# One-value adapter id spread by a matmul, a later issue of x1, and the last plane in two halves

**Profiler page.** How to read it: one execution, slowest core, us unless ns; L and a number is a source line. 1 busy time by engine, 2 the same in 40 slices (tenths; PEclk the granted TensorE clock), 3 DMA queues, 4 the chain that set the end, 5 groups by cost and what they waited for, 6 DMA issues and landing times.

```text
span 289.5 us, 3796 instructions; the slowest of 8 cores (283.0 to 289.5 us)
## 1 busy us (share of the span) xinstructions
PE 276.5 (96%) x1310; PEld 215.9 (75%) x1310; DVE 160.8 (56%) x740; ACT 107.1 (37%) x192; POOL 44.2 (15%) x55
## 2 busy tenths in 40 slices
PE   7795999999999999999999999999899999989995
PEld 7573888888888888888888778887898965355672
DVE  0337728644333018215008400687799999998875
ACT  1328528172241055213038512154727612614200
POOL 4232522112212111132111000000000000324000
PEclk9997999999999999999999999999999999999999
DMA  2889996332232224212322000000960792195407
GB/s 74 222 255 319 262 308 264 102 118 72 78 131 83 72 80 142 72 72 92 128 72 72 0 2 0 0 2 1 314 125 0 185 208 48 17 209 161 197 19 271
DMA packets 9875, 35.10 MB, mean 121 GB/s; under 512 B 1664, under 2 KB 1792, under 8 KB 8960
## 3 DMA queue, kind: packets, MB, share of 16 engines
q0 software_dynamic: 5200, 18.88, 21.4%
q1 hardware_dynamic: 4656, 15.99, 19.5%
HBM read 26.47 MB, written 4.19 MB: 106 GB/s over the span
## 4 chain that ended last, share of the span: by engine, by line
PE 88%; DMA 7%; DVE 2%; ACT 2%; issue 1%; POOL 0%; DVEq 0%
PE acc L975 57%; PE turn_ps L1065 5%; PE turn_ps L1085 4%; PE turn_ps L1095 3%; DMA w_raw<-wt,row_of 3%; DMA w_raw<-wt,first_row 2%; PE acc L1159 2%; PE acc L1143 2%; PE acc L1154 1%; PE acc L1095 1%; PE acc L1105 1%; PE acc L1005 1%; DMA ids_sb<-ids 1%; PE logit_ps L1119 1%; PE logit_ps L1011 1%; PE logit_ps L1014 1%
## 5 line engine op out<-in xcount | busy, mean ns | idle before, releaser
L975 PE MATMUL acc<-x_hi,w_hi 128*128 128x512 f32 x176 | 69.4, 394 | 3.3 <-DVE x_lo L652 3.3
L666 DVE TENSOR_TENSOR w_lo<-w_raw,w_hi 128x1024 fp32r<-128x1024 f32 x31 | 37.5, 1223 | 58.8 <-ACT w_hi L392 58.5
L975 PE MATMUL acc<-x_hi,w_lo 128*128 128x512 f32 x176 | 69.0, 392 | 0.0
L975 PE MATMUL acc<-x_lo,w_hi 128*128 128x512 f32 x176 | 69.0, 392 | 0.0
L337 POOL DMA_INDIRECT w_raw<-wt,row_of x31 | 34.1, 1100 | 111.4 <-PE acc L975 92.5
L975 PEld LDWEIGHTS acc<-x_hi,w_hi 128*128 128x128 f32 x176 | 33.4, 190 | 11.4 <-issue 3.7
L392 ACT ACTIVATE w_hi<-w_raw 128x1024 fp32r<-128x1024 f32 x31 | 32.1, 1052 | 19.5 <-DMA w_raw<-wt,row_of 19.5
L975 PEld LDWEIGHTS acc<-x_lo,w_hi 128*128 128x128 f32 x176 | 33.5, 190 | 7.1
L975 PEld LDWEIGHTS acc<-x_hi,w_lo 128*128 128x128 f32 x176 | 33.3, 189 | 7.2
L975 PE MATMUL acc<-w_hi,x_hi 128*128 128x512 f32 x64 | 25.6, 399 | 0.0
L975 PE MATMUL acc<-w_hi,x_lo 128*128 128x512 f32 x64 | 25.0, 390 | 0.0
(11 more groups left out here) (187 smaller groups left out, 367.2 us busy)
## 6 DMA issues: line engine op xcount, KB each, us to landing
x_raw<-xt SPq DMA_DIRECT2D x8, 512.0 KB, 6.9
grouped<-cond_rows SPq DMA_DIRECT2D x12, 256.0 KB, 6.0
planes<-xr SPq DMA_DIRECT2D x2, 1024.0 KB, 7.0
planes<-xr POOLq DMA_DIRECT2D x4, 512.0 KB, 7.7
out<-planes SPq DMA_DIRECT2D x4, 512.0 KB, 3.1
out<-planes SPq DMA_DIRECT2D x8, 256.0 KB, 2.0
wb_raw<-wb SPq DMA_DIRECT2D x1, 1024.0 KB, 11.1
grouped<-cond_last SPq DMA_DIRECT2D x4, 256.0 KB, 10.6
```

Of the source, the lines that this page charges most:

```text
L666: tt(w_lo[:, slot, :, :], w_raw[:, slot, :].rearrange("p (k c) -> p k c", k=UNIT_CHUNKS), w_hi[:, slot, :, :].bitcast(F32), ALU.subtract). ...
L975: mm = nc.tensor.matmul(acc[part][:], halves[a][:, cut], whole[b], start=(chunk == 0 and m == 0), stop=(chunk == CHUNKS - 1 and m == 2))
```

**Old kernel.**

- median of three runs: 288.13 us
- the three runs: 287.51, 288.13, 332.26 us
- the profiled execution, its own time: 291.28 us
- its span (slowest core, 2): 289.5 us
- spans of cores 0 to 7: 285.3, 286.2, 289.5, 283.0, 283.2, 285.1, 284.0, 284.5 us
- busy on core 2: PE 276.5 (96%), DVE 160.8 (56%), ACT 107.1 (37%), POOL 44.2 (15%)

**Task.**

```python
w = weight[adapter_ids]
c = einsum('bsi,boi->bso', x, w)                     # the adapter's projection
c_norm = c * rsqrt(mean(c * c, -1) + RMS_EPS)
H_res  = sinkhorn_log((c_norm @ W_res.T).reshape(B, T, 4, 4) + H_res_base)   # 50 iterations
H_pre  = softmax(c_norm @ W_pre.T + H_pre_base)
H_post = softmax(c_norm @ W_post.T + H_post_base)
H_res  = (1 - g) * I + g * H_res                     # g = sigmoid(gate)
s = c.reshape(B, T, 4, 512)                          # four streams
y = einsum('btnc,btn->btc', s, H_pre) @ W_branch
out = x + (einsum('btij,btjc->btic', H_res, s) + einsum('btc,btn->btnc', y, H_post)).reshape(B, T, 2048)
```

**Patch.**

- The id is loaded as one value into one partition. VectorE makes it a float, TensorE multiplies a row of 128 ones (made by GpSimd) by it, and so puts it into column 0 of a PSUM bank in all partitions; the two tables of row numbers read it there.
- x1 is issued when the first part of the first unit's weights is in, instead of when x0 is in.
- The unread transposes are 34 in one piece instead of 40 and 6, and stand behind the new matmul.
- The last of the late planes is added in two halves of 256 columns, and each half is stored by its own DMA.

```diff
-WARM_UP, WARM_AGAIN = 40, 6
+WARM_UP = 34
...
+        one_row = over("one_row", [1, P], F32, place + C * 4)
+        id_value = over("id_value", [1, 1], F32, place + 2 * C * 4)
...
-        ids_sb = sb("ids_sb", [P, 1], I32)
+        ids_sb = sb("ids_sb", [1, 1], I32)
...
         def _(sp):
-            sp.dma_start(ids_sb[:], ids.to_broadcast([P, 1])).then_inc(ids_in, 16)
+            sp.dma_start(ids_sb[:], ids).then_inc(ids_in, 16)
             sp.wait_ge(ids_in, 16)
             for u in range(PASS_UNITS):
                 if u == 1:
-                    sp.wait_ge(x_in[0], 16)
+                    sp.wait_ge(first_w_in, 16)
...
-            for k, n in enumerate(LATE):
+            for k, n in enumerate(LATE[:-1]):
                 sp.wait_ge(added_out, k + 1)
                 sp.dma_start(out[n // 2, :, n % 2 * C:(n % 2 + 1) * C], planes[:, n, :]
                              ).then_inc(stored, 16)
-            sp.wait_ge(stored, (GROUP_PLANES // 2 + GROUP_PLANES) * 16)
+            n = LATE[-1]
+            for half in range(2):
+                cols = slice(half * C // 2, (half + 1) * C // 2)
+                sp.wait_ge(added_out, len(LATE) + half)
+                sp.dma_start(out[n // 2, :, n % 2 * C + cols.start:n % 2 * C + cols.stop],
+                             planes[:, n, cols]).then_inc(stored, 16)
+            sp.wait_ge(stored, (GROUP_PLANES // 2 + GROUP_PLANES + 1) * 16)
...
+            nc.gpsimd.memset(one_row[:], 1.0).then_inc(row_made, 1)
             nc.gpsimd.memset(ident[:], 0.0).then_inc(ident_zero, 1)
...
-                tt(planes[:, n, :], mix_bank[(k + 1) % len(mix_bank)][:], planes[:, n, :], ALU.add
-                   ).then_inc(added_out, 1)
+                cuts = [0, C // 2, C] if k == len(LATE) - 1 else [0, C]
+                for a, b in zip(cuts, cuts[1:]):
+                    tt(planes[:, n, a:b], mix_bank[(k + 1) % len(mix_bank)][:, a:b],
+                       planes[:, n, a:b], ALU.add).then_inc(added_out, 1)
...
             dve.wait_ge(ids_in, 16)
+            nc.vector.tensor_copy(id_value[:], ids_sb[:]).then_inc(id_ready, 1)
+            dve.wait_ge(id_spread, 1)
             dve.wait_ge(rows_ready, 2)
             nc.vector.scalar_tensor_tensor(
-                out=first_row[:], in0=ids_sb[:].to_broadcast([P, UNIT_CHUNKS]),
+                out=first_row[:], in0=turn_ps[1][:, 0:1].to_broadcast([P, UNIT_CHUNKS]),
...
-                out=row_of[:], in0=ids_sb[:].to_broadcast([P, UNITS]), scalar=float(UNITS * P),
+                out=row_of[:], in0=turn_ps[1][:, 0:1].to_broadcast([P, UNITS]), scalar=float(UNITS * P),
...
+            pe.wait_ge(row_made, 1)
+            pe.wait_ge(id_ready, 1)
+            nc.tensor.matmul(turn_ps[1][:, 0:1], one_row[:], id_value[:], start=True, stop=True
+                             ).then_inc(id_spread, 1)
             pe.wait_ge(ident_ready, 1)
             for _ in range(WARM_UP):
                 nc.tensor.transpose(turn_ps[0][:, 0:P], ident[:], ident[:])
-            pe.wait_ge(x_hi_ready, 1)
-            for _ in range(WARM_AGAIN):
-                nc.tensor.transpose(turn_ps[0][:, 0:P], ident[:], ident[:])
             first_unit()
```

More of the change, by code:

```diff
@@ L196, in build @@
         mix_bank = acc + [gather_ps] + turn_ps
+        row_made, id_ready, id_spread = sem("row_made"), sem("id_ready"), sem("id_spread")
         ids_in, rows_ready, row_of_ready = sem("ids_in"), sem("rows_ready"), sem("row_of_ready")
```

**After the run.** The edit cost 6.7% of the run time.

The changed kernel takes 308.23 us (median of ten runs, 306.73 to 326.67) against 289.25 us for the kernel before: a ratio of 1.0671, 95% interval 1.0601 to 1.0742. The prediction was 287.1 us.

A forecast was written before the change was run, and what follows sets the result against it. It took the head as bound by the id, then by TensorE (core 4) or transfers (core 2, the slowest). Gains of 0.7 + 0.2 + 0.1 = 1.0 us off 288.1 gave about 287.1 us, between 285.2 and 289.0.

The forecast's parts named there:

- The chain of work behind 30 us: The work after the first 30 us of the kernel; claimed to be untouched by the change, with no gain or loss counted.
- The tables of rows: Head: the one-value id brings the row tables, x0 and the first weights about 0.7 us earlier.
- x1 behind the first weights: Head: leaves the engines to the first weights for a time, perhaps 0.5 us for the first matmul; counted 0.2 us.
- The last plane in halves: End: the second half add ends with the whole or 0.1 us later, its store half as large; 0.1 us gained.
- The sum of 1.0 us: Whole kernel: 0.7 at the head, 0.2 for x1 and 0.1 at the end, taken off 288.1 us.
- the way to the other side: Head: TensorE idles before the first unit and its clock drops, or x1 is late; 2 us lost, 289.5 us.

**Why the prediction was wrong.**

The cause of the 19 us. The granted clock of TensorE, 1.00 before, is 0.81 from about 14 to 175 us. On one core that is 0.2625 instead of 0.2275 us a product, 21.3 us over 160 (an estimate from two pieces of 36 products). It strikes pairs of neighbouring cores (0 and 1, 2 and 3, ...), called fallen pairs here, and the slowest core sets the time. Shown most directly inside one execution of the changed kernel: of two cores with the same program and nearly the same DMA share (0.38 and 0.37), the one at 0.81 took 304.1 us and the one at 1.00 took 284.0.

The page "TensorE: Matmul & The Clock Gate" of the Trainium skill, in Part 1, has a peak-current limiter that takes the clock to 13/16, or 1.95 GHz, once a third core of a die runs dense matmuls. 13/16 is 0.8125, and the measured 0.81 agrees. That current is what sets it off here no run shows. Two of its statements differ from the traces, and the traces decide: it has the whole die throttled, while here single pairs fell beside a pair at full clock; and it has the throttle last as long as the load, while here it ended after about 160 us with TensorE busy 5.00 of the next 5.00 us at 1.00, and the kernel before ran its 160 us of products on eight cores at 1.00. The end comes near that of the weights, though: on the fallen cores the last of them land at 168.3 to 171.7 us, their last splits end at 173.0 to 176.1, and the clock returns at 173.6 to 176.1. Whether the 0.81 ends by a time of its own or with that work no run separates.

Step by step:

- "The chain of work behind 30 us is untouched." This is the step that failed. Its instructions are untouched, their clock is not. The forecast had a lower clock only as a short idle effect worth 2 us at the head; the 0.81 level stood in no row of the profiled execution of before. But the measured times of before held a sign of it: one of its ten runs took 308.64 us, as the changed kernel does, and on two of the three chips of the experiments 4 of 24 and 5 of 44 of its pairs fell. The change did not create the fall; it raised its odds, from 4 of 24 to 17 of 20 pairs on one chip and from 5 of 44 to 12 of 32 on another (executions with a fallen pair: from 4 of 6 to 5 of 5, and from 5 of 11 to 7 of 8).
- The tables of rows would come 0.7 us earlier, by a load of 2.2 us and 0.6 us for the copy, the matmul and its hand-overs. The direction was right, the gain was larger in most places: the load took 1.2 us (0.75 to 1.95) and the rest 0.88 (1.95 to 2.83), and the tables start at 2.83 us on the profiled core against 4.26 on that of before. That pair flatters the change; over the eight cores the median is 2.88 against 4.00, 1.1 us earlier.
- x1 behind the first weights would gain 0.2 us. The sign was wrong where it was measured. With that edit alone the kernel before took 1.005 times as long (1.0007 to 1.0093), no clock fallen, and its median core span rose from 284.9 to 285.6 us. In the changed kernel the first weights were split at 8.09 us on core 0, but x1 landed there at 15.5, and TensorE stood still for 2.00 us ahead of unit 1.
- The last plane in halves would gain 0.1 us. From the start of its add to the end of the span it is 3.18 us, before 3.17: no gain to be seen, though the cores differ by more than 0.1 us here. The two half adds take 0.76 us together, the whole one 0.69.
- The sum of 1.0 us. On cores whose clock did not fall the changed kernel has median spans of 284.4, 283.7 and 284.8 us in its three measurements, and the kernel before has 284.65 and 285.1 beside the last two. So 0.3 to 1.0 us were gained where the clock held. The time counts the slowest core, where this drowns.
- Taken as the way to the other side: TensorE idle ahead of the first unit because the later transposes are gone, or x1 late for unit 1, at 2 us by waits or half clock. (2 us on top of 287.1 are 289.1; the 289.5 that it gives lies even outside its own range, which ends at 289.0.) The first did not happen: TensorE went into unit 0 without a pause on all eight cores. The second did, on core 0 alone: a wait of 2.00 us, then 3.4 us at the lower level of 0.50, and a span of 307.0 us where the other seven have 303.7 to 305.1. Its price was about right, and it was small beside the 20 us of the 0.81 level, a mechanism that the forecast did not have. These are also the parts whose undoing lowers the odds of the fall, but the forecast named them for another reason.

Which part of the change sets the fall off. With x1 put back, everything else kept, 1 of 24 pairs fell where the changed kernel had 12 of 32 on the same chip, and the time was that of the kernel before (ratio 0.9986, 0.9932 to 1.004). With the 46 transposes put back, x1 kept late, 4 of 16 fell where the changed kernel had 17 of 20. So undoing either part brought the share of fallen pairs back to about that of before, each on the one chip where the changed kernel ran beside it, in six and in four executions. That is few: with the 46 transposes three of the four still had a fallen pair and took about 307 us or more. x1 moved alone, in the kernel before, set off none of 40, but on a chip where the kernel before showed none of 96 either, so this does not acquit it.

What stays open is why. Ruled out by runs: TensorE going from the transposes into the products without a pause (with 46 transposes it did so too, with none of 40 pairs fallen; with TensorE idle for 0.75 to 2.74 us ahead of the products all eight cores of the profiled execution fell), products that start too early (held back by about 1.5 us on the same chip, 22 of 24 fell), and the wait for x1 ahead of unit 1 (on core 0 the clock falls at 13.3 us, that wait comes at 14.7). The traces leave one hint. Counting each core from its own first instruction, on the two chips where pairs fell in the experiments, and in the first profile of the changed kernel, the two cores of each of the 13 fallen pairs began unit 0 within 0.03 to 0.63 us of each other; of the 11 pairs at full clock in the same traces and in those with one part put back, seven began 0.70 to 1.29 us apart. In the kernel before all four pairs of the profiled execution began 0.84 to 1.25 us apart; there the broadcast id arrived between 3.29 and 4.50 us, while the single value and its matmul have the tables start within 2.83 to 3.07 us on all cores. So the new id could make cores start more alike, and so could a late x1, which leaves the first weights the DMA engines, and holding unit 0 back for the last split. That is argued, not shown, and the hint is weaker than it looks: in each fallen pair the fall reads 0.20 or 0.21 us later on one of the two cores, and lasts equally long on both. If it is one event for both, their first instructions are 0.2 us apart, and from the fall the 13 starts lie 0.10 to 0.84 us apart, which overlaps the seven. Besides, the other four pairs at full clock began 0.19 to 0.39 us apart, on the chip that showed no falls with 46 transposes all four pairs began within 0.11 to 0.55 us and kept their clock, and no run set the distance by itself. The one-value id was never taken out with the rest kept, so its share is open as well.

**What to carry to other kernels.**

When a change at the head of an eight-core kernel moves the time by 20 us, look at the granted clock of each core before any wait: spans in two groups with means of 1.00 and 0.90 tell it at once. A kernel whose runs scatter (here seven at 287 to 290 us, one at 308 and two above 330) may already have such falls, and an edit worth 1 us on paper can multiply their odds; count the executions and the cores, on more than one chip, before an edit is blamed or acquitted. On one of the three chips four kernels with a part of the change gave 2 fallen pairs in 136, which would have acquitted everything.

**What the runs showed of the hardware.**

- A third clock level of 0.81 of full speed, granted to neighbouring pairs of cores together, while other pairs of the same die kept 1.00. In all 13 fallen pairs of the traces the level lasts equally long on both cores, to 0.01 us, though their products began at different times and one core of one pair spent 3.4 us of it at 0.50.
- It lasted 159.4 to 162.4 us in these 13 pairs: on core 0 from 13.3 to 174.6 us in the changed kernel, from 15.1 to 174.9 with unit 0 held back. The beginning follows the core's first product by 4.3 to 5.5 us. The end falls close to that of the weight transfers and their splits, so that the length need not be a time of its own.
- At 0.81 a product of 512 columns comes every 0.2625 us, against 0.2275 at full clock: 15% more, where the ratio of the clocks alone (1 / 0.8125) would give 23%.
- Chips differ, or the times at which they were used: for the kernel before 0 of 96, 4 of 24 and 5 of 44 pairs fell on three chips, one session each.
- A load of one id into one partition took 1.2 us to the first instruction behind it (0.75 to 1.95 us), with 0.24 us between the earliest and the latest core; the same id broadcast to 128 partitions took 2.5 to 3.8 us.
